# Selective scan of a two-layer recurrent network: states summed by turnings in PSUM, the gate on token rows, the convolution as diagonal products

**Profiler page.** How to read it: one execution, slowest core, us unless ns; L and a number is a source line. 1 busy time by engine, 2 the same in 40 slices (tenths; PEclk the granted TensorE clock), 3 DMA queues, 4 the chain that set the end, 5 groups by cost and what they waited for, 6 DMA issues and landing times.

```text
span 2837.3 us, 37942 instructions
## 1 busy us (share of the span) xinstructions
PE 2620.3 (92%) x13202; PEld 1988.3 (70%) x13202; DVE 2090.6 (74%) x2883; ACT 1659.7 (58%) x2779; POOL 1217.1 (43%) x754
## 2 busy tenths in 40 slices
PE   7999989999999998996998989989989889899898
PEld 5998889899999997884655656555656556566565
DVE  6776656566666664767887887987878888978787
ACT  5454444444444444666685666766756755767564
POOL 3224553100000005205665656657556566566575
PEclk9999999999999998997999999989989999899899
DMA  4553343444444434424553545545445445445453
GB/s 148 188 190 123 136 149 127 138 140 140 140 139 141 140 131 144 154 88 155 178 172 126 171 147 162 163 132 178 150 134 176 137 158 168 158 155 166 133 179 119
DMA packets 221853, 423.69 MB, mean 149 GB/s; under 512 B 24642, under 2 KB 105154, under 8 KB 221651
## 3 DMA queue, kind: packets, MB, share of 16 engines
q1 hardware_dynamic: 215506, 404.27, 43.3%
q0 software_dynamic: 6144, 16.79, 1.8%
HBM read 343.91 MB, written 77.07 MB: 148 GB/s over the span
## 4 chain that ended last, share of the span: by engine, by line
PE 70%; DVE 10%; issue 9%; ACT 7%; POOL 2%; another core or an unknown queue 1%; DMA 0%; POOLq 0%; DVEq 0%; SPq 0%; ACTq 0%
PE pb L1327 11%; PE pb L1305 11%; PE pb L1942 10%; PE pb L797 8%; PE pb L2028 7%; PE pb L2023 6%; DVE pb L1762 5%; PE pb L789 2%; PE pb L1974 2%; PE pb L1991 2%; PE pb L1957 2%; ACT pb L1883 1%; PE pb L909 1%; ACT L1883 1%; PE pb L828 1%
## 5 line engine op out<-in xcount | busy, mean ns | idle before, releaser
L1686 POOL TENSOR_TENSOR UU<-dx,BB 128x1024 f32<-128x1024 f32 x256 | 613.7, 2405 | 480.5 <-PE pb L1942 474.6
L1942 PE MATMUL pb<-UU,ident 128*128 128x512 f32 x1024 | 496.7, 617 | 0.0
L1883 ACT ACTIVATE pb<-dt,al 128x512 f32<-128x512 f32 x512 | 346.6, 688 | 86.2 <-DVE UU L1766 77.9
L1232 DVE TENSOR_TENSOR HL<-HF,HH 128x512 fp32r<-128x512 f32 x248 | 171.3, 691 | 295.4 <-ACT HH L1147 289.5
L1766 DVE TENSOR_TENSOR UU<-pb,CC 128x512 f32<-128x512 f32 x512 | 354.0, 691 | 38.8 <-DMA CC<-bcd 3.4
L1143 ACT ACTIVATE HF<-pb,BU 128x512 f32<-128x512 f32 x248 | 171.0, 689 | 341.4 <-PE pb L1305 315.2
L1762 DVE TENSOR_TENSOR_SCAN pb<-pb,hs,UU 128x512 f32<-128x512 f32 x256 | 328.5, 1283 | 49.8 <-ACT pb L1883 38.4
L1942 PEld LDWEIGHTS pb<-UU,ident 128*128 128x128 f32 x1024 | 197.6, 197 | 223.7 <-issue 194.6
L1762 DVE TENSOR_TENSOR_SCAN pb<-pb,UU 128x512 f32<-128x512 f32 x256 | 313.1, 1223 | 44.9 <-ACT pb L1883 42.4
L2023 PE MATMUL pb<-HAh,WH 128*128 128x512 f32 x1024 | 312.3, 444 | 19.5 <-ACT HAh L1920 7.8
L1106 POOL DMA_INDIRECT ya<-yg,sl x32 | 33.2, 1039 | 631.6 <-DMA yg<-YO 560.9
(11 more groups left out here) (287 smaller groups left out, 5190.0 us busy)
## 6 DMA issues: line engine op xcount, KB each, us to landing
WH<-fhd SPq DMA_DIRECT2D x176, 512.0 KB, 3.3
BB<-bcd SPq DMA_DIRECT2D x256, 256.0 KB, 4.8
CC<-bcd SPq DMA_DIRECT2D x256, 256.0 KB, 4.8
raw<-in_w1a SPq DMA_DIRECT2D x23, 1024.0 KB, 5.1
raw<-in_w2a SPq DMA_DIRECT2D x23, 1024.0 KB, 7.6
xg<-zt SPq DMA_DIRECT2D x23, 512.0 KB, 5.9
TM<-xg SPq DMA_DIRECT2D x23, 512.0 KB
yg<-YO SPq DMA_DIRECT2D x23, 512.0 KB, 3.1
```

The lines of the kernel that those rows point to most:

```text
L1232: e.tensor_tensor(HH[q % 4][1][:], HF[q % 2][:], HH[q % 4][0][:].bitcast(F32), ALU.subtract).then_inc(s_hl, 1)
L1686: e.tensor_tensor(ubuf(n)[:], dx[:, 2 * p:2 * p + 2, :], BB[n % 4][:].rearrange("p (a m) -> p a m", a=1).to_broadcast([P, 2, 512]), ALU.mu ...
L1883: e.activation(abank(n, c)[:], dt[:, 2 * p + c, :], ACT.Exp, scale=al1[:, 2 * p + c, s:s + 1]).then_inc(c_a.sem, 1)
L1942: t = e.matmul(pb[3 + c][:], ident[:], ubuf(n)[:, c, :], start=(s == 0), stop=(s == 15))
```

**Timings so far.**

- median of 3 runs: 2845.73 us (2833.29 to 2847.2)
- profiled execution, its own time: 2839.01 us
- its span in the profile: 2837.3 us
- TensorE matmul busy: 2620.3 us (92%)
- VectorE busy: 2090.6 us (74%)
- ScalarE busy: 1659.7 us (58%)
- GpSimd busy: 1217.1 us (43%)
- mean granted TensorE clock: 0.962

**Computes.**

```python
# second layer, mixer: x is (B, T, 256), D_INNER = 512, D_STATE = 16, D_CONV = 4
xz = jnp.einsum('btd,ed->bte', x, in_proj_w)
xc, z = jnp.split(xz, 2, axis=-1)
conv = jax.lax.conv_general_dilated(jnp.transpose(xc, (0, 2, 1)), conv_w, window_strides=(1,),
        padding=[(D_CONV - 1, 0)], feature_group_count=D_INNER, ...) + conv_b[None, :, None]
xs = jnp.transpose(_silu(conv), (0, 2, 1))
A = -jnp.exp(A_log)
x_dbl = jnp.einsum('bti,oi->bto', xs, x_proj_w)      # dt_r, Bv, C
dt = jax.nn.softplus(jnp.einsum('btr,ir->bti', dt_r, dt_proj_w) + dt_proj_b)
a = jnp.exp(dt[..., None] * A[None, None])
u = dt[..., None] * Bv[:, :, None, :] * xs[..., None]
_, h = jax.lax.associative_scan(_affine_combine, (a, u), axis=1)
y = jnp.einsum('btis,bts->bti', h, C) + xs * D_skip[None, None, :]
y = y * _silu(z)
return jnp.einsum('bti,di->btd', y, out_proj_w)
```

**Modification.** The skip term becomes products of `xs` with a diagonal matrix `dg`, which open the PSUM sum with tokens on partitions. Each state's product is turned (transposed) by TensorE into that sum, four 128x128 tiles for each group of channels, in place of one product with the identity over 512 columns. `z` is computed with tokens on partitions as well, VectorE multiplies the sum by it (`yd`), and TensorE turns the result back (`tb`), with ScalarE copying it out, before the output projection. From the second block on, the convolution is four products with diagonal matrices `cwd` in PSUM, and ScalarE adds the bias (`cv`). `xs` is held once instead of twice, `WH` has three buffers instead of four, and the merge's cost figures and some places of pieces differ.

```diff
-        HS, HF_, HH_, HO, FSHIFT = 2.89, 3.39, 6.6, 5.49, 4.0
+        HS, HF_, HH_, HO, FSHIFT = 3.64, 3.57, 6.6, 7.6, 3.4
...
-        xs = [sbt("xs0", [P, 4, 512])]
+        xs = sbt("xs", [P, 4, 512])
...
+        dg = sbt("dg", [P, 4, P])
...
+        iz = sbt("iz", [P, 2, 512])
+        cwd = sbt("cwd", [P, 4, 4, P])
...
-        WH += [sbt(f"WH{i}", [P, 1024], FR) for i in (1, 2, 3)]
+        WH += [sbt(f"WH{i}", [P, 1024], FR) for i in (1, 2)]
...
-                (0, 0, "yd", 1, -1), (0, 3, "op", 0, -1), (0, 4, "od", 0, -1), (0, 1, "dt", 2, 0), (0, 2, "da", 2, 0), (0, 3, "sp", 2, 0),
-                (0, 4, "dt", 3, 0), (0, 5, "da", 3, 0), (0, 6, "sp", 3, 0), (0, 7, "z", 0, 0), (0, 8, "zz", 0, 0), (0, 9, "z", 1, 0),
-                (0, 10, "zz", 1, 0), (0, 11, "z", 2, 0), (0, 12, "zz", 2, 0), (0, 13, "z", 3, 0), (0, 14, "zz", 3, 0), (1, 1, "yd", 0, 0),
-                (1, 0, "in", 0, 1), (1, 2, "cv", 0, 1), (1, 1, "in", 1, 1), (1, 3, "cv", 1, 1), (1, 3, "in", 2, 1), (1, 4, "cv", 2, 1),
-                (1, 4, "in", 3, 1), (1, 6, "cv", 3, 1), (1, 6, "si", 0, 1), (1, 7, "xp", 0, 1), (1, 8, "dt", 0, 1), (1, 9, "da", 0, 1),
-                (1, 10, "sp", 0, 1), (1, 10, "dt", 1, 1), (1, 11, "da", 1, 1), (1, 12, "sp", 1, 1)):
...
+                (0, 1, "yd", 1, -1), (0, 2, "tb", 1, -1), (0, 5, "op", 0, -1), (0, 6, "od", 0, -1), (0, 2, "dt", 2, 0), (0, 3, "da", 2, 0),
+                (0, 4, "sp", 2, 0), (0, 7, "dt", 3, 0), (0, 8, "da", 3, 0), (0, 9, "sp", 3, 0), (0, 10, "z", 0, 0), (0, 11, "zz", 0, 0),
+                (0, 11, "z", 1, 0), (0, 12, "zz", 1, 0), (0, 12, "z", 2, 0), (0, 13, "zz", 2, 0), (0, 13, "z", 3, 0), (0, 14, "zz", 3, 0),
+                (1, 1, "yd", 0, 0), (1, 2, "tb", 0, 0), (1, 3, "cv", 0, 1), (1, 2, "in", 0, 1), (1, 5, "cv", 1, 1), (1, 3, "in", 1, 1),
+                (1, 5, "cv", 2, 1), (1, 3, "in", 2, 1), (1, 6, "cv", 3, 1), (1, 5, "in", 3, 1), (1, 7, "si", 0, 1), (1, 9, "xp", 0, 1),
+                (1, 9, "dt", 0, 1), (1, 10, "da", 0, 1), (1, 11, "sp", 0, 1), (1, 11, "dt", 1, 1), (1, 12, "da", 1, 1), (1, 13, "sp", 1, 1)):
...
# GpSimd
-                elif kind == "yd":
-                    e.wait_ge(*v_y.at(2 * i + 1, blk))
-                    e.wait_ge(*v_z.at(2 * i + 1, blk))
-                    e.tensor_tensor(zg[:, 2 * i:2 * i + 2, :], zg[:, 2 * i:2 * i + 2, :], dx[:, 2 * i:2 * i + 2, :], ALU.mult).then_inc(p_yg.sem, 1)
...
# VectorE
-        CV = {"cv": range(4), "cva": (0, 1), "cvb": (2, 3)}
+        CV = {"cva": (0, 1), "cvb": (2, 3)}
...
                 elif kind == "yd":
                     e.wait_ge(*q_y.at((i, 15), blk))
-                    for c in (2 * i, 2 * i + 1):
-                        e.scalar_tensor_tensor(out=dx[:, c, :], in0=xs[blk % 2][:, c, :], scalar=dk[:, c:c + 1], in1=pb[3 + c % 2][:],
-                                               op0=ALU.mult, op1=ALU.add).then_inc(v_y.sem, 1)
+                    e.wait_ge(*v_z.at(3, blk))
+                    for b in range(2):
+                        part = zg[:, 2 * b:2 * b + 2, 2 * i * P:2 * (i + 1) * P]
+                        e.tensor_tensor(part, pb[3 + b][:].rearrange("p (a m) -> p a m", a=2), part, ALU.mult).then_inc(v_y.sem, 1)
...
# ScalarE
+                elif kind == "cv":
+                    e.wait_ge(*q_cv.at(i, blk))
+                    if blk:
+                        e.wait_ge(*q_y.at((1, 0), blk - 1))
+                        e.wait_ge(*p_dx.at(i, blk - 1))
+                    e.activation(xs[:, i, :], wk("cv", blk, i)[:], ACT.Identity, bias=cb[:, i:i + 1]).then_inc(c_cv.sem, 1)
...
+                elif kind == "tb":
+                    e.wait_ge(*q_tb.at(2 * i + 1, blk))
+                    for c in (2 * i, 2 * i + 1):
+                        e.activation(ygate(c), wk("tb", blk, c)[:].rearrange("p (a m) -> p a m", a=2), ACT.Copy).then_inc(c_tb.sem, 1)
...
# TensorE
+            def skip(blk, p):
+
+                if blk or p:
+                    e.wait_ge(*(v_y.at(1, blk) if p else v_y.at(3, blk - 1)))
+                for j in range(4):
+                    for c in range(2):
+                        e.matmul(ypart(j, c), xs[:, 2 * p + c, j * P:(j + 1) * P], dg[:, 2 * p + c, :],
+                                 start=(j % 2 == 0 and c == 0), stop=False, skip_group_check=True)
...
             def add_up(n):
                 blk, (p, s) = n // 32, su[n % 32]
+                if n == 0:
+                    e.wait_ge(s_zer, 2 + 4)
+                if s == 0:
+                    skip(blk, p)
                 for c in range(2):
                     e.wait_ge(*v_mu.at((p, s, c), blk))
-                    if s == 0 and n >= 16:
-                        e.wait_ge(*(v_y.at(c, blk) if p else v_y.at(2 + c, blk - 1)))
-                    t = e.matmul(pb[3 + c][:], ident[:], ubuf(n)[:, c, :], start=(s == 0), stop=(s == 15))
+                    for j in range(4):
+                        t = e.matmul(ypart(j, c), ubuf(n)[:, c, j * P:(j + 1) * P], ident[:], is_transpose=True,
+                                     start=False, stop=(s == 15), skip_group_check=True)
                 t.then_inc(q_y.sem, 1)
...
+                elif kind == "cv":
+                    bk = wk("cv", blk, i)
+                    e.wait_ge(*c_in.at(f"x{i}", blk))
+                    if blk == 1 and i == 0:
+                        e.wait_ge(s_zer, 2 + 4 + 16)
+                    e.wait_ge(*wkfree("cv", blk, i))
+                    for k in range(4):
+                        t = e.matmul(bk[:], cwd[:, i, k, :], xc[i % 2][:, k:k + 512], start=(k == 0), stop=(k == 3))
+                    t.then_inc(q_cv.sem, 1)
...
-                        t = e.matmul(bk[:], iw[:, j, (4 + i) * P:(5 + i) * P], XB[:, j, :], start=(j == 0), stop=(j == 1))
+                        t = e.matmul(bk[:], XB[:, j, i * P:(i + 1) * P], iz[:, j, :], start=(j == 0), stop=(j == 1))
...
+                elif kind == "tb":
+                    e.wait_ge(*v_y.at(2 * i + 1, blk))
+                    for c in (2 * i, 2 * i + 1):
+                        bk = wk("tb", blk, c)
+                        e.wait_ge(*wkfree("tb", blk, c))
+                        for j in range(4):
+                            t = e.transpose(bk[:, j * P:(j + 1) * P], zg[:, j, c * P:(c + 1) * P], ident[:])
+                        t.then_inc(q_tb.sem, 1)
                 elif kind == "op":
-                    e.wait_ge(*p_yg.at(1, blk))
+                    e.wait_ge(*c_tb.at(3, blk))
```

More of the change, by code:

```diff
@@ L1341, in program @@
         at[0] = bot
-        iw = sbt("iw", [P, 2, 1024])
+        iw = sbt("iw", [P, 2, 512])
         cw = sbt("cw", [P, 4, 4])
@@ L1361, in program @@
         at[0] = bot + 32768
-        xs.append(sbt("xs1", [P, 4, 512]))
+        dt = [sbt("dt1", [P, 2, 512])]
+        dx = [sbt("dx1", [P, 2, 512])]
         zg = sbt("zg", [P, 4, 512])
@@ L1366, in program @@
         at[0] = free_rows
-        dt = sbt("dt", [P, 4, 512])
-        dx = sbt("dx", [P, 4, 512])
+        dt.insert(0, sbt("dt0", [P, 2, 512]))
+        dx.insert(0, sbt("dx0", [P, 2, 512]))
         BB = [sbt(f"BB{i}", [P, 512]) for i in range(3)]
@@ L1386, in program @@
         s_wc, s_wf, s_bcd, s_x2l, s_out, s_xb = (sem(n) for n in ("s_wc", "s_wf", "s_bcd", "s_x2l", "s_out", "s_xb"))
-        s_bl, s_cl, s_wh = [sem(f"s_bl{i}") for i in range(4)], [sem(f"s_cl{i}") for i in range(3)], [sem(f"s_wh{i}") for i in range(4)]
+        s_bl, s_cl, s_wh = [sem(f"s_bl{i}") for i in range(4)], [sem(f"s_cl{i}") for i in range(3)], [sem(f"s_wh{i}") for i in range(3)]
         s_al, s_neg, s_fsh, s_zer, s_lo, s_lr = (sem(n) for n in ("s_al", "s_neg", "s_fsh", "s_zer", "s_lo", "s_lr"))
@@ L1398, in program @@
         v_cv = Count(sem("v_cv"), [(i, k) for i in range(4) for k in range(4)])
+        q_cv, c_cv = Count(sem("q_cv"), list(range(4)), -4), Count(sem("c_cv"), list(range(4)), -4)
+        q_tb, c_tb = Count(sem("q_tb"), list(range(4))), Count(sem("c_tb"), list(range(4)))
         v_sp, v_z, v_y, v_op = (Count(sem("v_" + n), list(range(k))) for n, k in (("sp", 4), ("z", 4), ("y", 4), ("op", 2)))
@@ L1403, in program @@
         p_u = Count(sem("p_u"), su)
[L1404 removed]
+        p_add = Count(sem("p_add"), [0])
         f_pe = Count(sem("f_pe"), [*[f"f{it}.{m}" for it in range(8) for m in range(2)], *[f"h{m}.{it}" for m in range(2) for it in range(8)], "o0", "o1"])
@@ L1413, in program @@
         for half, s, kind, q, ahead in (
[6 rows of a table removed]
-            AFTER.setdefault((half, s), []).insert(99 if kind in ("op", "dt", "z", "in", "xp") else 0, (kind, q, ahead))
-        COST = {"yd": 1.5, "od": 1.4, "da": 0.0, "sp": 0.7, "zz": 0.8, "cv": 2.8}
[6 rows of a table added]
+            AFTER.setdefault((half, s), []).insert(99 if kind in ("op", "dt", "z", "in", "xp", "tb", "cv") else 0, (kind, q, ahead))
+        COST = {"yd": 1.4, "od": 1.4, "da": 0.0, "sp": 0.7, "zz": 0.8}
         def scan_pieces():
@@ L1431, in scan_pieces @@
                         yield ("y", blk, p), 0.0
```

(69 more changed lines are left out.)

38 lines of the change are left out of this document (17 added, 21 removed).

**Effect.** New time over old: 0.9962, so close to no change.

| | before | after |
|---|---|---|
| median | 2841.14 us (2833.29 to 2847.44, 20 runs) | 2830.31 us (2821.66 to 2836.79, 20 runs) |
| ratio to before | | 0.9962, 95% interval 0.9954 to 0.9970 |
| TensorE busy | 2620.3 us | 2557.3 us |
| VectorE busy | 2090.6 us | 1971.1 us |
| ScalarE busy | 1659.7 us | 1699.1 us |

A forecast was written before the change was run, and what follows sets the result against it. The prediction took TensorE's sum to set the pace in a second-layer block. TensorE's net 31 us and 40 us of its idle time given back made about 70 us less: 2775 us, between 2700 and 2855.

The forecast's parts named there:

- TensorE's sum sets the pace: In a second-layer block TensorE, busy 194 of 210 us against VectorE's 174, was taken to set the pace.
- TensorE's net of 31 us less: Sum over states 191 us less by turnings, minus 160 us added for convolution, skip term and turning back.
- VectorE's 120 us: VectorE loses the convolution in seven of eight blocks: 120 us, or 17 us in a block; VectorE is not the limit.
- A third of TensorE's idle time, 40 us, given back: Of TensorE's some 130 us idle, partly waits for VectorE and buffers it frees, a third, 40 us, comes back.
- ScalarE takes 60 copies, which its idle time should hold: ScalarE takes on 60 copies of about 0.6 us, which its third of idle time should hold.
- The other side: Turnings at 0.197 us take 403 us, TensorE's net is 66 us more, about 2910 us; chance of slower 0.17.

**Why the prediction was wrong.**

- **What set the measured outcome.** The change took 63 us of TensorE's and 120 us of VectorE's work away, and the time fell by only 11 us, because 53 of the 63 us came back as idle time of TensorE (217.0 to 269.6 us of the span). Behind TensorE's limit lay others at nearly the same time. Followed back from the end, the chain of waits ran through TensorE for 683 us of the second layer's six middle blocks before and for 551 us after, and through ScalarE for 151 and 259 us: ScalarE writes the decays that VectorE's scans need, in a fixed list behind table loads, gelus and copies. A pair of runs shows that this list holds a part of the time: with the gelu replaced by the identity, which takes some 167 us of ScalarE's work away and leaves TensorE's products, the kernel before gained 18 us (0.6%) and the kernel after 69 us (2.4%), and the chain of the latter was back on TensorE (741 of 1099 us); over the six blocks alone the gains were 26 and 49 us. About half of the 49 us was TensorE's clock, whose mean rose from 0.94 to 0.97 there.
- **Two more limits in other steps of a block.** Where the new convolution products stand, TensorE itself still sets the pace: in these four of a block's 32 steps the chain runs through it alone, for all of their 224 us over the six blocks, and with three of the four taps left out, 72 us of products, the kernel took 54 us less (1.9%). In the first five steps the chain runs mostly through VectorE, which is busy for 184 of 201 us over the six blocks, and about 70 of TensorE's 129 us of idle time lie there, where the kernel before had 40; that this is VectorE's order is read from the trace and was not tested.
- **"TensorE's sum sets the pace."** This step failed: a saving in TensorE's busy time was carried over to the time one for one, with TensorE expected to be busy less and still to be the limit. Even before, the chain ran through TensorE for only 683 of these 1171 us, and VectorE was busy 174 of 210 us in the window: the next limits were close.
- **TensorE's net of 31 us less.** The direction was right and the size too small: 63 us in all, 74 us on the lines of the sum. A turning cost 270.0/2048 = 0.132 us, not 0.149; the convolution 100.7 us against 106, the skip term 34.3 against 35, the turning back 17.9 against 19. But the sum of busy time isn't the time, and it isn't fixed either: with 288 products of the first hidden layer's low part left out, 60 us by the busy time of their line, the kernel came out 1.0% slower. In steps 6 to 11 of a block, where they had begun, the granted clock fell from 1.00 to 0.91, and TensorE was busy for 31.1 us with fewer products, where it had been 31.3.
- **VectorE's 120 us.** Right as work (2090.6 to 1971.1 us). They were expected to shorten waits, and VectorE was held not to be the limit. Its scans waited longer instead (232.4 us for decays, 80.8 before). With the convolution back on VectorE and the same list of pieces the kernel takes 1.0026 of before, against 0.9962, so in that list this move is worth 0.6%, about 18 us. What the turnings and the new gate bring in a list made for them alone was not tried.
- **"A third of TensorE's idle time, 40 us, given back."** This step failed too, and in sign: over the six middle blocks its idle time grew from 103 to 129 us.
- **"ScalarE takes 60 copies, which its idle time should hold."** Its idle time did: 28 copies took 0.69 us and 32 took 0.59, and it ends at 60% busy. But its list takes things in turn, and idle time doesn't say what stands behind what. In step 9 of a block a decay stood behind a softplus and three table loads of 1.28 us. In the convolution's stretch one stood behind two copies that each waited 2.75 us for TensorE, and VectorE stood still for 11.30 us. Spreading the convolution over more steps cut the longest wait to 8.4 us and the time not at all (0.9958), so the bunching itself is not the loss.
- **The other side**, turnings at a weight load's pace of 0.197 us, did not come: loads of the new form take 0.144 us in the mean, and eight turnings go in about 1.04 us. The Trainium skill, page TensorE: Matmul & The Clock Gate, section Part 4: PE-mode transpose, puts one turning at about 275 ns in a kernel; the record here is 278 ns in the mean, and the pace of a row of them is half of that.
- **What stays open.** Steps 0 to 8 of a block, about 60 us, took much the same with less TensorE work elsewhere and with the gelu's table loads gone; whether VectorE's own order or the row of feed-forward pieces holds them was not tried. The trace of the kernel after shows no wait of TensorE for a weight transfer; the effect of the three weight buffers and of the single `xs` on the time was not isolated.

**What to carry to other kernels.**

An engine at 92% is the limit only until something is taken from it; before counting its saved time, look at the next chain, here scans waiting for decays in another engine's list, and price it by making that chain cheaper in the kernel before and after. Where several engines take one fixed list, work moved off an engine pays only at the steps where that engine is what ends the wait; the distance between like instructions from step to step, compared over variants whose work differs in those steps, shows them. A run that takes work from TensorE prices it only if the granted clock stays. A change in a merge's weights is a change of its own: the same engines' work took 1.0209 or 1.0026 of before by the list alone.

**What the runs showed of the hardware.**

- Turnings that bring a new stationary tile each and add up in PSUM ran at 0.132 us apiece (270.0 us for 2048), so four take 0.53 us, against 0.97 us for the old product over 512 columns.
- Less work on TensorE can cost time. Mean granted clocks were 0.962 before, 0.954 after, 0.940 with the low-part products left out and 0.933 with the convolution on VectorE and the list kept, with TensorE busy for 92%, 90%, 89% and 88% of the span. With the low part out TensorE was busy 2.3 of the 3.9 us of a block's step 7 (means of six blocks), where it had been 3.4, and step 8 ran at a mean clock of 0.63, where it had been 1.00; step 9 grew from 9.7 to 12.6 us. The Trainium skill, page TensorE: Matmul & The Clock Gate, section Part 1: The HAM clock gate, says that the gate follows how busy TensorE has been; these runs agree.
- A change of ScalarE's table showed as 1.28 us and the next activation started at once (load at 2209.17, decay at 2210.47). The Trainium skill, page ScalarE: Activation LUTs, section What ACT_TABLE_LOAD costs, gives 1283 ns for the load, which the trace shows too, and about 2.66 us for a whole change; here only the 1.28 us are seen, and the measurement decides.
